# Three layer norms a batch of the second attention, scaled by ScalarE instead of VectorE

### What is the reference?

```python
def _layernorm(x, axis=-1, eps=1e-05):
    m = jnp.mean(x, axis=axis, keepdims=True)
    v = jnp.var(x, axis=axis, keepdims=True)
    return (x - m) / jnp.sqrt(v + eps)
...
    # attention b: 16 heads of 8, causal softmax; ffn: router, 2 of 8 experts,
    # sum with its input, then a layer norm of its own (eps 1e-12) times ln_w plus ln_b
    x = x + _L0_attn_a_ref(_layernorm(x), ...)
    x = x + _L0_ffn_ref(_layernorm(x), ...)
    x = x + _L0_attn_b_ref(_layernorm(x), ...)
    x = x + _L0_ffn_ref(_layernorm(x), ...)
    return x
```

### What does the change do?

ScalarE applies the three norms as activations, `Identity(scale * x + bias)`, with the reciprocal deviation of a token as its scale and minus mean times reciprocal deviation as its bias. VectorE makes that bias for the four tiles in one small operation (`shift_of`) at the step where it scaled before. ScalarE's norms stand behind the exponentials of their step. The buffers written are the same; three new small tiles hold the biases and three new semaphores announce them.

```diff
--- before.py
+++ after.py
@@ -177,6 +177,7 @@
         topf = sb("topf", [P, T, 2])
         gap, ratio, one_more = sb("gap", [P, T]), sb("ratio", [P, T]), sb("one_more", [P, T])
         less_mean = sb("less_mean", [P, 2, T])
+        lesser = {k: sb(f"{k}_lm", [P, 2, T]) for k in ("z", "l2", "l3")}
         share = sb("share", [P, B, T, 2])
         chosen = sb("chosen", [P, T, 2, E])
         picks = sb("picks", [P, 2, T, E], BF16)
@@ -237,6 +238,7 @@
             sem(k + "_vareps", 2 if k == "la" else 1)
             sem(k + "_rstd", 1)
             sem(k + "_normed", T)
+            sem(k + "_shift", 1)
         sem("r_terms", 2)
         sem("r_scaled", T)
         sem("xn_turned", 1)
@@ -720,6 +722,12 @@
                     ac.wait_ge(S["pair_mm"], at("pair_mm", h, u + 1))
                     act(probs(h, lo, hi), bank[2 + (3 * h + u) % 2][:, 0:hi - lo], ACT.Exp, "exp_done", scale=SCALE)
 
+            def norm(k, dst, src, n):
+                ac.wait_ge(S[k + "_shift"], at(k + "_shift", n, 1))
+                for t in range(T):
+                    act(dst[:, t, :], src[:, t, :], ACT.Identity, k + "_normed",
+                        scale=ln[k][3][:, n % 2, t:t + 1], bias=lesser[k][:, n % 2, t:t + 1])
+
             def pv_copy(n):
                 ac.wait_ge(S["pv_done"], at("pv_done", n, 1))
                 wait(ac, "pv_turned", n - 1, 1)
@@ -752,6 +760,11 @@
                 if 0 <= s - LAG < NHEADS:
                     exps(s - LAG)
                 if 0 <= b + 1 < B:
+                    if r == 3:
+                        norm("z", z[:, (b + 1) % 2, :, :], z[:, (b + 1) % 2, :, :], b + 1)
+                    if r == 6:
+                        wait(ac, "t2_turned", b, 1)
+                        norm("l2", nrm2, X[:, b + 1, :, :], b + 1)
                     if r == 7:
                         misc_copy(hT2[:, :], MISC, "t2_turned", "t2_copied", b + 1, ("v_mm", b, 1))
                     if r == 8:
@@ -769,6 +782,8 @@
                 if 0 <= b - 1 < B:
                     if r == 10:
                         misc_copy(oT2[:, :], BACK, "o_turned", "o_copied", b - 1, ("wo_done", b - 2, 1))
+                    if r == 13:
+                        norm("l3", H[:, b - 1, :, 0:D], X[:, b - 1, :, :], b - 1)
                     if r == 14:
                         h_copy(B + b - 1, TURN)
                 if 0 <= b - 2 < B and r == 1:
@@ -804,6 +819,14 @@
                 for t in range(T):
                     nc.vector.tensor_scalar(dst[:, t, :], src[:, t, :], mv[:, n % 2, t, 0:1], rs[:, n % 2, c + t:c + t + 1],
                                             ALU.subtract, ALU.mult).then_inc(S[k + "_normed"], 1)
+
+            def shift_of(k, n):
+                _, mv, _, rs = ln[k]
+                ve.wait_ge(S[k + "_rstd"], at(k + "_rstd", n, 1))
+                wait(ve, k + "_normed", n - 2, T)
+                nc.vector.scalar_tensor_tensor(out=lesser[k][:, n % 2, :], in0=mv[:, n % 2, :, 0], scalar=-1.0,
+                                               in1=rs[:, n % 2, 0:T], op0=ALU.mult, op1=ALU.mult
+                                               ).then_inc(S[k + "_shift"], 1)
 
             def ktv_max(n):
                 ve.wait_ge(S["ktv_done"], at("ktv_done", n, 1))
@@ -1144,13 +1167,12 @@
                     if r == 2:
                         z_stats(b + 1)
                     if r == 3:
-                        norm("z", z[:, (b + 1) % 2, :, :], z[:, (b + 1) % 2, :, :], b + 1)
+                        shift_of("z", b + 1)
                     if r == 5:
                         ve.wait_ge(S["z_affine"], at("z_affine", b + 1, 2))
                         stats("l2", X[:, b + 1, :, :], b + 1, 1e-5)
                     if r == 6:
-                        wait(ve, "t2_turned", b, 1)
-                        norm("l2", nrm2, X[:, b + 1, :, :], b + 1)
+                        shift_of("l2", b + 1)
                     if r == 9:
                         low_part(k_lo, MISC, k_hi, "k", b + 1)
                     if r == 11:
@@ -1162,7 +1184,7 @@
                     if r == 12:
                         x3_sum(b - 1)
                     if r == 13:
-                        norm("l3", H[:, b - 1, :, 0:D], X[:, b - 1, :, :], b - 1)
+                        shift_of("l3", b - 1)
                 if 0 <= b - 2 < B:
                     if r == 0:
                         router_1(B + b - 2, TURN)
```

### What did one profiled run look like?

One profiled execution on the slowest core, in us unless ns is written; L12 is line 12 of the kernel. 1 busy time (PEld: TensorE's weight loads), 2 busy tenths in 40 slices (PEclk: granted clock), 3 DMA queues, 4 the chain that ended last, 5 costly groups with the idle time before them and its releaser, 6 DMA issues.

```text
span 1094.6 us, 18673 instructions
## 1 busy us (share of the span) xinstructions
PE 840.1 (77%) x5870; PEld 648.6 (59%) x5870; DVE 612.5 (56%) x2294; ACT 422.9 (39%) x908; POOL 410.3 (37%) x415
## 2 busy tenths in 40 slices
PE   3566750999994499998989898989998359999800
PEld 2444530899994256665656565665665249999800
DVE  2666552232222387778796978787865413322276
ACT  2222310444441135545545454545555124444312
POOL 3636656475553110104031131304020428555545
PEclk9758765999997579999999999999999769999955
DMA  3937503676673342415234161515250057767452
GB/s 102 294 99 234 191 30 118 185 236 233 224 230 113 131 131 87 148 68 158 97 103 153 39 196 39 177 59 165 68 181 1 27 166 229 239 227 226 153 158 77
DMA packets 113825, 158.53 MB, mean 145 GB/s; under 512 B 12672, under 2 KB 84352, under 8 KB 113728
## 3 DMA queue, kind: packets, MB, share of 16 engines
q1 hardware_dynamic: 93408, 92.27, 26.8%
q10 hardware_dynamic: 11232, 46.17, 13.6%
q0 software_dynamic: 9088, 18.89, 4.9%
HBM read 84.83 MB, written 72.45 MB: 144 GB/s over the span
## 4 chain that ended last, share of the span: by engine, by line
PE 58%; DVE 26%; issue 4%; DMA 4%; POOL 4%; ACT 1%; SPq 1%; ACTq 0%; DVEq 0%; POOLq 0%
PE bank L1287 13%; PE bank L1278 13%; DVE hmax L1051 8%; PE bank L1353 7%; PE bank L1323 6%; PE bank L1338 4%; POOL xg L361 3%; PE bank L1195 3%; PE bank L1327 2%; DVE arena L1015 2%; PE bank L1269 2%; DVE z L999 2%; DVE l_st L789 2%; PE bank L1342 1%; PE bank L1306 1%
## 5 line engine op out<-in xcount | busy, mean ns | idle before, releaser
L651 ACT ACTIVATE arena<-bank 128x512 f32<-128x512 f32 (+1 forms) x392 | 200.2, 528 | 199.9 <-PE bank L1342 153.4
L1051 DVE TENSOR_REDUCE hmax<-bank 128x1 f32<-128x512 f32 (+3 forms) x512 | 221.2, 483 | 87.8 <-PE bank L1327 82.0
L1323 PE MATMUL bank<-k_alone,q_stack 128*128 128x512 f32 (+3 forms) x512 | 176.8, 388 | 40.0 <-DVE hmax L1051 27.2
L651 ACT ACTIVATE yl<-bank,arena 128x256 f32<-128x256 f32 x312 | 122.9, 475 | 159.6 <-PE bank L1278 159.5
L1338 PE MATMUL bank<-q_stack,k_alone 128*128 128x512 f32 (+3 forms) x512 | 169.1, 371 | 2.3 <-ACT arena L651 2.3
L361 POOL DMA_INDIRECT xg<-H,slot x128 | 124.8, 975 | 91.5 <-DVE slot L895 55.4
L1287 PEld LDWEIGHTS bank<-arena,yl 128*128 128x128 f32 x1248 | 151.3, 192 | 3.9
L1287 PE MATMUL bank<-arena,yl 128*128 128x128 f32 x1248 | 151.6, 275 | 0.0
L1278 PE MATMUL bank<-arena 128*128 128x256 f32 x624 | 150.6, 385 | 0.0
L370 POOL DMA_INDIRECT yg<-z,dest x104 | 99.9, 960 | 108.2 <-DVE dest L969 88.1
L1323 PEld LDWEIGHTS bank<-k_alone,q_stack 128*128 128x128 f32 x512 | 92.2, 201 | 60.8 <-DVE hmax L1051 44.0
(11 more groups left out here) (184 smaller groups left out, 1067.5 us busy)
## 6 DMA issues: line engine op xcount, KB each, us to landing
arena<-in_experts ACTq DMA_DIRECT2D x78, 578.0 KB
xg<-pad_rows SPq DMA_DIRECT2D x34, 1056.0 KB, 8.2
arena<-xg SPq DMA_DIRECT2D x78, 132.0 KB
q_stack<-q_rows SPq DMA_DIRECT2D x32, 256.0 KB, 2.6
k_alone<-k_rows SPq DMA_DIRECT2D x128, 64.0 KB, 2.3
yl<-yg SPq DMA_DIRECT2D x24, 256.0 KB, 4.9
k_rows<-parts SPq DMA_DIRECT2D x24, 256.0 KB, 2.6
q_rows<-parts SPq DMA_DIRECT2D x24, 256.0 KB, 2.2
```

What stands on the lines that cost most here:

```text
L651: return nc.scalar.activation(out_, in_, fn, **kw).then_inc(S[name], 1)
L1051: nc.vector.tensor_reduce(hmax[:, p, j, qt:qt + 1], src[:, c:c + (qt + 1) * P], AX.X, ALU.max).then_inc(S["max_done"], 1)
L1323: nc.tensor.matmul(to[:, c0:c0 + (qt + 1) * P], q_stack[:, n % RK, qt * P:(qt + 1) * P], k_alone[:, n % RK, h % 4, 0:(qt + 1) * P], start= ...
```

### How fast was the old version?

| | |
|---|---|
| median of three runs | 1100.69 us (1099.6 to 1100.83) |
| the profiled execution's own time | 1096.38 us |
| its span | 1094.6 us |
| mean granted TensorE clock | 0.888 of full |
| TensorE matmuls busy | 840.1 us (77%) |
| VectorE busy | 612.5 us (56%) |
| ScalarE busy | 422.9 us (39%) |
| GpSimd busy | 410.3 us (37%) |
| one steady batch of attention b, 560 to 620 us: TensorE, VectorE, ScalarE busy | 54.06, 47.58, 30.52 us of 60 |
| granted clock in that stretch | 1.00 |

### What was expected?

The attention stage was taken as paced by TensorE and VectorE in turns, with TensorE also waiting for ScalarE's exponentials. Terms: 2.4 + 4.5 + 0.7 = +7.6 us, 1108.3 us; predicted 1108 us, 8 times in 10 between 1101 and 1113.

### What happened to the run time?

New time over old: 1.0072, so slower.

The changed kernel takes 1107.9 us (median, 1106.86 to 1108.36) against 1100.67 us before: a ratio of 1.0072 (95% interval 1.0059 to 1.0085), 7 us slower. The profiled execution took 1108.36 us with a span of 1106.6 us; its distance of 12.0 us from the span before is larger than that of the medians, as the profiled execution before (1096.38 us) lay 4.3 us under its median (and the one after 0.5 us above its own), and the traces are already 3.96 us apart at the first z combine (350.14 and 354.10 us), ahead of all that was changed.

The account below looks back on a forecast made before the run.

Parts of the forecast that it names:

- ScalarE's price of a norm: On ScalarE, four activations a norm: about 4 x 0.41 = 1.64 us, plus about 0.17 us for the bias.
- Serial norms: First batch's two norms and last batch's third hold TensorE up: 3 x about 0.8 = +2.4 us.
- The third norm in the loop: VectorE's 0.74 us cost goes, but exponentials behind the norm delay the pair matmul 0.65 us; seven times, +4.5 us.
- The first norm in the loop: Same +0.65 us, mostly absorbed at TensorE's 0.58 us maxima wait one head later: about +0.1, seven times, +0.7 us.
- The second norm: In the loop it falls under the values matmuls on either engine: 0.
- The relief of VectorE: At the loop's third norm, VectorE's 1.11 us of scaling costs TensorE 0.74 us, and this goes.
- The way to the other side: ScalarE's norms slip in without holding up TensorE: about 1093 us; faster by over 0.2% given 0.11.

### Why was the prediction right, and which term was mis-sized?

The forecast was 1108 us against 1107.9 measured. The first, second and third norm below are z, l2 and l3 of the diff; in the loop means between the heads of the attention, where TensorE works on other heads meanwhile. A slip is how much later a matmul starts than in the kernel before.

**The main cause.** The change put four activations, 1.65 us together, ahead of the exponentials in ScalarE's order at a step where TensorE soon needs the first exponential to free a bank. In the changed kernel TensorE's pair matmuls wait 18.3 us for ScalarE, before 2.3 us. From the starts of the matmuls, 4.7 us of the 7.2 us arise so, at norms with exponentials behind them, and 2.2 us at three norms that nothing overlaps; 0.9 us come back at one norm without exponentials behind it. That this order is the cause, and not the amount of work on ScalarE, is shown for the third norm by a kernel with the same instructions in which only the third norm's activations stand behind the next exponentials: it took 1097.7 us, against 1107.9 us for the change and 1101.85 us for the kernel before measured beside it. The Trainium skill says in "PSUM — Partial Sum Buffer" (Engine vs sequencer instructions) that the queues of ScalarE, VectorE and GpSimd are strictly first in, first out; the traces agree: at a third norm the first exponential's input was complete at 482.37 us, and the exponential began only as the norm ended, at 483.87 us.

**ScalarE's price of a norm: right.** Forecast 4 x 0.41 = 1.64 us plus 0.17 us for the bias; measured 1.65 us and 0.15 to 0.16 us. The Trainium skill gives for an activation ("ScalarE: Activation LUTs", What ACT_TABLE_LOAD costs) 186 ns plus 0.833 ns an element, about 93 ns more for each operand read by pointer, and an overlap of about 93 ns between neighbours. For 128 elements with scale and bias by pointer that is an estimate of 479 ns for one and 1.64 us for four; the trace has a mean of 482 ns and 1.65 us, so it agrees.

**Serial norms: right.** Three norms that nothing overlaps were to cost about 0.8 us each. They cost 0.73 us each: from the bias to the reader's start 1.92 us, where VectorE's scaling took 1.19 us. That is 2.2 us of the forecast 2.4.

**The third norm in the loop: right mechanism, too large.** Forecast: VectorE's 0.74 us comes back, but the exponentials stand behind the norm and the pair matmul starts 0.65 us late, seven times, 4.5 us. Measured: each costs 0.43 us, 3.0 us in all. This is the term that was mis-sized: 4.5 us forecast, 3.0 measured. With the 5.19 us taken off by which this batch had already slipped, the norm began at 477.12 us and not at 477.2, the exponentials at 478.68 and not at 478.9 (they start 0.09 us before the norm's last activation ends), and the matmul at 479.39 us, where 479.6 was forecast and 478.95 stood before. With this norm alone on ScalarE the kernel took 1104.96 us against 1101.1 us, +3.9 us, its serial part included.

**The first norm in the loop: the sum right, its parts not.** Forecast: the same delay, mostly absorbed one head later, where TensorE waited 0.58 us for VectorE's maxima, +0.1 us, seven times. That step failed: the wait one head later stayed (0.61 us). What went was a wait of 0.63 us at the same head's own logits, and the pair matmul now waits 1.14 us for ScalarE. In the batch read closely this costs 0.43 us, as at a third norm, and about 0.2 us of it is made good before the next head's logits begin. That the order is the cause here too is read from these waits; no run moved the first norm alone. Six of the seven cost 0.22 to 0.43 us, 1.7 us together. The first of the seven has no exponentials behind it, as the pipeline of heads is just starting, and there the relief of VectorE came through: the logits matmul before had waited 0.87 us for the maxima and now does not. The two make +0.8 us, near the forecast 0.7, by luck. With this norm alone on ScalarE the kernel took 1102.86 us, +1.8 us.

**The second norm: right.** Forecast at nothing. It lies under the values matmuls on either engine, and the values matmuls behind it slip by no more than 0.01 us.

**The relief of VectorE: gone, as forecast, and shown apart.** With VectorE given back four idle scalings at the first and third norm, the kernel took 1108.19 us against 1107.9 us without: where TensorE waits for ScalarE anyway, VectorE's free microsecond buys nothing. Only at the one first norm without exponentials behind it did the idle scalings cost, 0.9 us in the trace. Taken without the wait for ScalarE, as in the kernel with the third norm behind the exponentials, the relief is worth more than the 0.74 us that the forecast named for the third norm: 0.93 to 0.95 us a batch, which is about the whole difference between VectorE's four scalings (1.11 us) and its one bias (0.15 us).

**What the sum leaves.** 2.2 + 3.0 + 0.8 = 6.0 us against 7.2 us between the medians. In the profiled executions a further 0.77 us shows at the end of the attention stage, where eight output matmuls took 1.90 us and not 1.13. There the granted clock was 0.54 after and 1.00 before. It does not go with the change: the kernels with only the third norm on ScalarE, with both norms moved and with the idle scalings added have these matmuls in 1.13 us at a clock of 1.00, those with only the first norm on ScalarE and with only the third norm moved have them in 2.05 us at 0.50. The rest is not traced, and may be scatter: the kernel before had medians of 1100.67, 1101.1 and 1101.85 us in three sets of runs, and against the last two the change is 6.8 and 6.05 us slower.

**The way to the other side.** A faster kernel was put at 1093 us, for norms that slip in without holding TensorE up. The kernel with the third norm behind the exponentials goes that way for one of the two norms: 1097.7 us, against 1101.85 us for the kernel before beside it.

### What carries over to other kernels?

When work moves to an engine with idle time, its share of busy time (39% here) says little: look at which instruction of that engine comes next in its order and who waits for it, and put the new work behind that one, under a stretch in which the engine's readers are busy with something else. The same twelve activations a batch made the kernel 7 us slower, or 4 us faster (2.5 us by the ratio of the runs), by the place of four of them. Moving work later is not free of risk: with the first norm put one step later as well, a chain through GpSimd and VectorE came later, gaps in TensorE's work grew from 1.11 to over 2.4 us, and the kernel took 1101.61 us, level with the kernel before. Its trace shows spells at half the clock behind four of six such gaps, and a small gain where the clock held.

### What did the runs show that had not been expected?

In the kernel with both norms moved, an idle time of TensorE of 2.69 us instead of 1.11 us was followed by values matmuls that took 4.49 us instead of 2.36, with a mean granted clock of 0.83 in the 20 us around them and of 1.00 in the 40 us behind. The trace has six such gaps, of 2.43 to 2.69 us. Values matmuls at the lower clock follow four of them; of the four gaps of 2.43 us, two are followed by slow ones and two keep the clock, so the gap's length alone does not decide it. The four steps of that trace, 7.8 us, are more than the whole effect of the change under study; it is the trace of the slowest of ten executions (1104.96 us, median 1101.61 us). The Trainium skill tells of a clock gate that goes by how busy TensorE has lately been ("TensorE: Matmul & The Clock Gate", Part 1: The HAM clock gate); the trace agrees in that the first matmul behind the gap is already slow, 0.58 us for a matmul that takes 0.38 us before the change.
